# A state-space loop whose three of sixteen input products a block are made by GpSimd and copied into PSUM by ScalarE

## What was changed

Steps 4, 9 and 14 of every block ("shared" steps) get their input in another way. The raw B rows go once to DRAM (a ScalarE copy out of PSUM ahead of the loop, then a store); each shared row is broadcast back by DMA into a buffer (two by turns, in the memory of xn); GpSimd multiplies it by m_du three steps ahead, behind its own product with C; ScalarE copies the result into PSUM; VectorE scans without a product of its own. Step u now uses the PSUM pair 0 or 2 by turns, the product is written over its own input, and put_b of step u+1 waits for the scan of step u-1.

```diff
--- before.py
+++ after.py
@@ -38,6 +38,7 @@
 NEG = -1e30
 QSCALE = float(HD) ** -0.5
 LOG1P_SPLIT = 2.0 ** -8
+SHARED = (4, 9, 14)
 
 
 class Counted:
@@ -96,6 +97,7 @@
         ps = ctx.enter_context(nc.psum_tensor("ps", [128, 8, 512], F32))
         region = {"A": sb("region_a", [128, 48 * 256]), "B": sb("region_b", [128, 48 * 256]),
                   "C": sb("region_c", [128, 64 * 256]), "D": sb("region_d", [128, 4 * 256])}
+        m_brows = nc.dram_tensor("m_brows", (NK * DST, TOK), F32).ap()
         m_rows = [nc.dram_tensor(f"m_rows{k}", (128, TOK), F32).ap() for k in range(NK)]
 
         def view(name, kb, shape, dt=F32, rows=128):
@@ -139,6 +141,8 @@
         m_u = view("C", 32, [NK, TOK])
         m_delta = [view("C", 48 + 4 * i, [B, S]) for i in range(2)]
         m_du = view("C", 56, [TOK])
+        m_braw = view("A", 28, [TOK])
+        m_bb = [xn[:, 4 * i:4 * i + 4, :].rearrange("p t n -> p (t n)") for i in range(2)]
         m_zs = view("C", 60, [TOK])
 
         wq = view("A", 0, [KH, NH * HD])
@@ -223,6 +227,21 @@
 
 
 
+        def shared(u):
+
+            return u % DST in SHARED
+
+        def shared_no(u):
+            return len(SHARED) * (u // DST) + SHARED.index(u % DST)
+
+        def own_products(u):
+
+            return sum(not shared(v) for v in range(u + 1))
+
+        def inputs(u):
+
+            return pair(2 * (u % 2))
+
         PROJ_ORDER = [("low rank", 0), ("B", 0), ("dt", 0), ("x", 0), ("C", 0), ("conv", 0)]
         for k in range(NK):
             if k < NK - 1:
@@ -301,6 +320,8 @@
             for part in range(3):
                 for a in range(2):
                     load(m_sb[32 * part:32 * part + 32, a, :], m_part[part][32 * a:32 * a + 32, :], "ld_sb")
+            sp.wait_ge(sem("m_braw"), 1)
+            sp.dma_start(m_brows, m_braw[0:64]).then_inc(sem("st_brows"), 16)
             store_rows(0)
             for u in range(NK * DST):
                 k, n = u // DST, u % DST
@@ -310,6 +331,13 @@
                     store_rows(k + 1)
                 if u >= 3:
                     sp.wait_ge(sem("m_hc"), u - 2)
+                if u + 4 < NK * DST and shared(u + 4):
+                    j = shared_no(u + 4)
+                    if j == 0:
+                        sp.wait_ge(sem("st_brows"), 16)
+                    if j >= 2:
+                        sp.wait_ge(sem("m_put"), j - 1)
+                    load(m_bb[j % 2], m_brows[u + 4:u + 5].partition_broadcast(128), f"ld_bb{j % 2}")
                 load(m_cb[u % 3], m_rows[k][8 * n:8 * n + 8].partition_broadcast(DST), f"ld_cb{u % 3}")
                 if k == NK - 1 and n >= 2 and n < DST - 2:
                     if n == 2:
@@ -376,6 +405,11 @@
                 if u >= 3:
                     pool.wait_ge(sem("m_y"), u - 2)
                 pool.tensor_tensor(m_hc[u % 3], m_h[u % 3], m_cb[u % 3], ALU.mult).then_inc(sem("m_hc"), 1)
+                if u + 3 < NK * DST and shared(u + 3):
+                    j = shared_no(u + 3)
+                    pool.wait_ge(sem("m_du"), (u + 3) // DST + 1)
+                    pool.wait_ge(sem(f"ld_bb{j % 2}"), 16 * (j // 2 + 1))
+                    pool.tensor_tensor(m_bb[j % 2], m_bb[j % 2], m_du, ALU.mult).then_inc(sem("m_pd"), 1)
                 if n == 4 and k >= 1:
                     gate(k - 1)
                 if k < NK - 1:
@@ -501,6 +535,7 @@
             step_in(0)
             part1(64)
             step_exp(0)
+            act.activation(m_braw[0:64], pair(2)[0:64], ACT.Copy).then_inc(sem("m_braw"), 1)
             step_log(0)
             act.wait_ge(sem("m_pad"), 1)
             lags(0)
@@ -514,6 +549,11 @@
                     act.wait_ge(sem("m_scan"), u - 2)
                 act.activation(m_da[u % 3][:, :, 1:S], m_delta[k % 2][:, :, 1:S], ACT.Exp,
                                scale=a_log[:, k, n:n + 1]).then_inc(sem("m_da"), 1)
+                if shared(u):
+                    j = shared_no(u)
+                    act.wait_ge(sem("m_pd"), j + 1)
+                    act.wait_ge(sem("m_scan"), u - 1)
+                    act.activation(inputs(u), m_bb[j % 2], ACT.Copy).then_inc(sem("m_put"), 1)
                 if k < NK - 1:
                     if n == 2:
                         step_in(k + 1)
@@ -885,11 +925,13 @@
                 if u == 0:
                     pe.wait_ge(sem("m_ax"), 1)
                     pe.wait_ge(sem("ld_sb"), 96)
+                elif u == 1:
+                    pe.wait_ge(sem("m_braw"), 1)
                 else:
-                    pe.wait_ge(sem("m_dbu"), u)
+                    pe.wait_ge(sem("m_scan"), u - 1)
                 for c in range(2):
-                    last = pe.matmul(ps[:, c, :], sel_b[:, u % 32, :], m_sb[:, u // 32, c * HALF:c * HALF + HALF],
-                                     start=True, stop=True)
+                    last = pe.matmul(ps[:, 2 * (u % 2) + c, :], sel_b[:, u % 32, :],
+                                     m_sb[:, u // 32, c * HALF:c * HALF + HALF], start=True, stop=True)
                 last.then_inc(sem("m_b"), 1)
 
             def add_state(u):
@@ -912,7 +954,7 @@
             put_b(0)
             for u in range(NK * DST):
                 k, n = u // DST, u % DST
-                if u + 1 < NK * DST:
+                if u + 1 < NK * DST and not shared(u + 1):
                     put_b(u + 1)
                 if u >= 2:
                     add_state(u - 2)
@@ -1514,17 +1556,22 @@
                 if n == 0:
                     dve.wait_ge(sem("m_u"), k + 1)
                     dve.wait_ge(sem("m_delta"), k + 1)
-                    after(dve.tensor_tensor(m_du, m_delta[k % 2].rearrange("p b t -> p (b t)"), m_u[:, k, :],
-                                            ALU.mult))
-                dve.wait_ge(sem("m_b"), u + 1)
-                if u >= 1:
-                    dve.wait_ge(sem("m_scan"), u)
-                dve.tensor_tensor(pair(2), pair(0), m_du, ALU.mult).then_inc(sem("m_dbu"), 1)
-                dve.wait_ge(sem("m_dbu"), u + 1)
+                    if k >= 1:
+                        dve.wait_ge(sem("m_scan"), u)
+                        dve.wait_ge(sem("m_pd"), len(SHARED) * k)
+                    dve.tensor_tensor(m_du, m_delta[k % 2].rearrange("p b t -> p (b t)"), m_u[:, k, :],
+                                      ALU.mult).then_inc(sem("m_du"), 1)
+                    dve.wait_ge(sem("m_du"), k + 1)
+                if shared(u):
+                    dve.wait_ge(sem("m_put"), shared_no(u) + 1)
+                else:
+                    dve.wait_ge(sem("m_b"), own_products(u))
+                    dve.tensor_tensor(inputs(u), inputs(u), m_du, ALU.mult).then_inc(sem("m_dbu"), 1)
+                    dve.wait_ge(sem("m_dbu"), own_products(u))
                 dve.wait_ge(sem("m_da"), u + 1)
                 if u >= 3:
                     dve.wait_ge(sem("m_hc"), u - 2)
-                dve.tensor_tensor_scan(m_h[u % 3], m_da[u % 3].rearrange("p b t -> p (b t)"), pair(2), 0.0,
+                dve.tensor_tensor_scan(m_h[u % 3], m_da[u % 3].rearrange("p b t -> p (b t)"), inputs(u), 0.0,
                                        ALU.mult, ALU.add).then_inc(sem("m_scan"), 1)
                 if n == 2 and k:
                     skip(k - 1)
```

## The computation

```python
def step(state, inp):
    u, dlt, Bs, Cs = inp
    dA = jnp.exp(dlt.reshape(b, NC, DPG)[..., None] * A_g)
    du = (dlt * u).reshape(b, NC, DPG)
    state = dA * state + du[..., None] * Bs[:, :, None, :]
    y = jnp.einsum('bgdn,bgn->bgd', state, Cs).reshape(b, D_INNER)
    return (state, y)
```

## The kernel as it stood

| | before |
|---|---|
| time, median of 3 | 991.39 us (991.15 to 991.79) |
| profiled execution: its time, its span | 989.19 us, 987.1 us |
| VectorE busy, whole span | 587.8 us (60%) |
| GpSimd busy | 253.0 us (26%) |
| ScalarE busy | 428.9 us (43%) |
| VectorE busy from 60 to 100 us | 38.78 of 40 us |
| GpSimd busy from 60 to 100 us | 32.72 of 40 us |
| ScalarE busy from 60 to 100 us | 17.84 of 40 us |
| TensorE busy from 60 to 100 us | 29.39 of 40 us |
| granted TensorE clock, 60 to 100 / 100 to 140 us | 1.00 / 0.91 |

### Its profile

How to read it: one execution, slowest core, us unless ns; L and a number is a source line. 1 busy time by engine, 2 the same in 40 slices (tenths; PEclk the granted TensorE clock), 3 DMA queues, 4 the chain that set the end, 5 groups by cost and what they waited for, 6 DMA issues and landing times.

```text
span 987.1 us, 12466 instructions
## 1 busy us (share of the span) xinstructions
PE 855.6 (87%) x5135; PEld 519.6 (53%) x5138; DVE 587.8 (60%) x718; ACT 428.9 (43%) x640; POOL 253.0 (26%) x116
## 2 busy tenths in 40 slices
PE   6777887886888999999999999998998989998665
PEld 3233333332454466666666766665884656666423
DVE  3999899999991333324235445538854443345674
ACT  4754555533416555556552212224553222221476
POOL 0278687786730000000000000001049930000000
PEclk9699899998999999999999999999599999999778
DMA  9556455556734000000000420030000000000001
GB/s 314 144 131 168 128 149 140 137 150 180 206 103 171 1 1 1 1 1 2 1 1 1 186 108 1 0 128 2 3 2 1 1 1 1 1 1 1 1 6 38
DMA packets 18456, 64.40 MB, mean 65 GB/s; under 512 B 3008, under 2 KB 4672, under 8 KB 17152
## 3 DMA queue, kind: packets, MB, share of 16 engines
q1 hardware_dynamic: 18400, 63.60, 21.8%
HBM read 60.05 MB, written 3.15 MB: 64 GB/s over the span
## 4 chain that ended last, share of the span: by engine, by line
PE 60%; DVE 24%; ACT 11%; issue 4%; DMA 0%; POOL 0%; DVEq 0%; ACTq 0%
PE ps L1014 11%; PE ps L1102 11%; DVE region_c L1527 10%; DVE ps L1522 6%; PE ps L1177 6%; PE ps L1161 5%; PE ps L1061 3%; PE ps L1083 3%; PE ps L903 3%; PE ps L857 2%; ACT region_c L612 2%; PE ps L1019 2%; PE ps L988 2%; PE ps L1216 1%; PE ps L1072 1%
## 5 line engine op out<-in xcount | busy, mean ns | idle before, releaser
L1102 PE MATMUL ps<-region_c 128*128 128x256 f32 x512 | 123.3, 389 | 2.2 <-ACT region_c L612 2.2
L378 POOL TENSOR_TENSOR region_c<-region_c,region_b 128x1024 f32<-128x1024 f32 x42 | 102.8, 2447 | 80.0 <-DVE region_c L1527 59.8
L1102 PEld LDWEIGHTS ps<-region_c 128*128 128x128 f32 x512 | 100.1, 196 | 39.1 <-issue 24.0
L390 POOL TENSOR_TENSOR x<-x,region_a 128x2048 f32<-128x2048 f32 x1 | 4.5, 4533 | 384.9 <-DVE xn L1441 384.9
L1527 DVE TENSOR_TENSOR_SCAN region_c<-region_c,ps 128x1024 f32<-128x1024 f32 x43 | 98.3, 2286 | 1.5
L903 PE MATMUL ps<-region_c,ident 128*128 128x512 f32 x168 | 86.2, 638 | 6.0 <-DVE region_c L1506 6.0
L1522 DVE TENSOR_TENSOR ps<-ps,region_c 128x1024 f32<-128x1024 f32 x64 | 78.9, 1233 | 9.9 <-PE ps L891 4.9
L1604 DVE COPY region_b<-ps 128x512 f32<-128x512 f32 x32 | 21.3, 688 | 100.3 <-PE ps L1072 100.3
L891 PE MATMUL ps<-region_b,sel_b 96*128 96x512 bf16 x128 | 41.8, 410 | 42.2 <-DVE ps L1522 42.1
L1014 PE MATMUL ps<-xnT,region_c 128*128 128x512 f32 x128 | 61.4, 609 | 4.0 <-ACT region_c L612 4.0
L612 ACT ACTIVATE region_c<-ps 128x512 f32<-128x512 f32 x64 | 34.1, 598 | 67.5 <-PE ps L1083 67.5
(11 more groups left out here) (221 smaller groups left out, 1527.6 us busy)
## 6 DMA issues: line engine op xcount, KB each, us to landing
region_b<-m_rows SPq DMA_DIRECT2D x43, 512.0 KB, 4.5
region_c<-m_rows SPq DMA_DIRECT2D x21, 512.0 KB, 4.6
region_a<-in_x_wo SPq DMA_DIRECT2D x2, 2048.0 KB, 12.3
m_rows<-region_b SPq DMA_DIRECT2D x4, 512.0 KB, 5.2
region_a<-in_x_wq SPq DMA_DIRECT2D x8, 256.0 KB, 4.6
region_b<-in_f_fc SPq DMA_DIRECT2D x1, 2048.0 KB, 8.4
region_b<-in_f_proj SPq DMA_DIRECT2D x1, 2048.0 KB, 12.8
region_a<-in_x_wqT SPq DMA_DIRECT2D x1, 2048.0 KB, 15.7
```

The lines of the kernel that those rows point to most:

```text
L378: pool.tensor_tensor(m_hc[u % 3], m_h[u % 3], m_cb[u % 3], ALU.mult).then_inc(sem("m_hc"), 1)
L1102: last = pe.matmul(tiles2(2 * (it // 4) + t // 2)[:, t % 2, :], o_T[:, a, 128 * t:128 * t + 128], wvo[:, 4 * (it % 4) + a, :], start=(it % ...
```

## A guess before measuring

VectorE was taken to set the loop's pace, 3.66 us a step. Sum: 991.4 - 15.2 - 3.5 + 1.1 + 1.5 = 975.3 us; predicted 975 us, range 970 to 984.

## Measured

Run time went down by 1.0%.

| | before | after |
|---|---|---|
| time, median (lowest to highest) | 991.27 us (991.04 to 991.79) | 980.92 us (978.72 to 984.25) |
| ratio, 95% interval | | 0.9898 (0.9868 to 0.9927) |
| profiled execution: its time, its span | 989.19 us, 987.1 us | 984.25 us, 982.5 us |
| start of the first scan | 37.4 us | 41.0 us |
| loop: start of the first scan to end of the last | 246.9 us | 237.2 us |

The change made the kernel 10.35 us faster; the sum of the forecast gave 16.1 us. The loop is 9.7 us shorter. What stands ahead of it and behind it varies from run to run: a second profile of the kernel before has its first scan at 40.0 us, and over all profiles of this study the rest takes 700.5 to 707.9 us although no kernel changes it.

A forecast was written before the change was run, and what follows sets the result against it.

The forecast's parts named there:

- What leaves VectorE: In the loop, twelve of 64 products leave VectorE, each taking 1.27 us: 15.2 us saved.
- What the second PSUM pair gives: In the loop, TensorE puts B two steps ahead, taking back about 3.5 of 4.9 us that products waited for B.
- What the work on GpSimd costs: Twelve GpSimd products in the loop, off the path; 1.5 us added for ends of blocks and late copies.
- 7.3 us still fits: At step 11, GpSimd's shared input, needing about 5.7 us and some 1.6 us late, still meets its scan.
- The prologue: Ahead of the loop, ScalarE's copy of raw B rows before the logarithm starts the loop about 1.1 us later.
- The way to a slower kernel: GpSimd, 23 operations a block, brings every shared input 2.31 us late: 27.7 us lost, about 1001.5 us; slower: 0.05.

## Afterwards

### Why the prediction was right, and where its sum was off

The forecast was 975 us in a range of 970 to 984 us; 980.92 us was measured. The direction was right, and the reason given holds: VectorE sets the pace of the loop, and work taken off it shortens the loop. With the gain that the forecast did not see undone (a product made to wait for the scan before it, as in the kernel before), the kernel still took 984.51 us, ratio 0.9939 (0.9919 to 0.9959), and the loop was 8.9 us shorter than before. But the size was 16.1 us by the sum and 10.35 us measured, and two terms of the sum were off by more than that difference, in opposite directions. That the time fell into the range owes something to luck: the two errors nearly cancelled.

- **What leaves VectorE: confirmed.** 15.2 us were forecast for twelve products; a shared step (one whose input GpSimd makes) is 3.45 - 2.20 = 1.25 us shorter than an ordinary one, 15.0 us for twelve.
- **What the second PSUM pair gives: mis-sized, and for another reason.** The forecast saw in it only B arriving earlier, and took 3.5 us. In fact a product that writes another pair no longer has to wait for VectorE's own scan before it: a step went from 3.66 to 3.45 us, 0.21 us in each of 63, some 13 us. With that one wait put back into the changed kernel a step took 3.66 us again. B itself did not arrive better: its waits grew from 4.9 to 7.2 us. TensorE stood 4.10 us for the skip term and then ran its sums at the lower clock, and VectorE asked for B earlier.
- **What the work on GpSimd costs: the step that failed.** The forecast asked only whether GpSimd's product would be ready in time for its shared scan, found that "7.3 us still fits", and added 1.5 us. The shared inputs did come in time; the longest wait for one was 0.2 us. But GpSimd, busy for nine tenths of blocks 1 and 2, was still in the middle of its own products when VectorE came to its selection and to delta times u, which read two SBUF tensors as GpSimd's products do. Then VectorE waits for GpSimd's instruction to end: the selection took 3.4 us instead of 1.3, after waiting up to 1.4 us for the polynomial; the first product of a block took 2.1 us instead of 1.2. Selections cost 8.8 us more than before and block starts 4.2 us more. About 10.8 of these 13 us are the longer instructions and the wait for the polynomial; the rest is the wait for the scan that the change puts in front of delta times u (0.2 us a block), and the 0.21 us that these steps did not gain.
- **The main cause of the outcome:** without waits the loop would have become 28 us shorter (0.21 us in each of 63 steps and 1.25 us in each of twelve); VectorE held at selections and block starts, most of it by late GpSimd work, took 13 us of that back, later B and a few small waits 5 to 6 us, and 9.7 us remained. With GpSimd's twelve products left out (a kernel that leaves out their multiplication) and the DMAs and copies kept, the loop took 229.0 us instead of 237.2, so 8.2 us are the price of the products themselves. With eight shared steps instead of twelve it took 232.9 us, and the kernel 976.6 us.
- **The two gains do not add up.** The second pair alone, without any product moved and without the wait in front of delta times u, took 981.19 us (loop 237.9 us); the moved products with the wait for the scan put back gave a loop of 238.0 us; both together took 980.92 us (loop 237.2 us). Without the wait in front of delta times u, both together gave a loop of 236.5 us. Either half by itself shortens the loop by about 9 us, and the other adds 0.8 to 1.4 us to that. What is lost to waits and held instructions grows with VectorE's pace: by the reckoning of the steps 14.0 us before, 18.3 and 22.7 us with one half, 32.6 us with both.
- **The Trainium skill, page "SBUF — State Buffer", section "Who interferes with whom"**, says that a VectorE instruction with two SBUF inputs contends with a GpSimd instruction that reads SBUF, that the shared ports are an exclusive lock for which the order of issue decides who blocks, and that a VectorE instruction with at most one SBUF input, outside the two-port modes, does not contend. The traces agree: 3.38 us for a product that began 0.05 us after GpSimd's, 1.20 us when it began 0.16 us before and GpSimd's took 3.26 us; the products with an input in PSUM took 1.21 us beside a busy GpSimd.
- **The prologue: confirmed, a little short.** 1.1 us were forecast for the additional ScalarE copy ahead of the logarithm; it took 1.01 us, and from the exponential ahead of it to the first scan the profiles with the copy take 1.4 us more in the mean than those without. The start of the first scan itself scatters by more than that.
- **The way to a slower kernel**, each shared input one GpSimd operation too late, did not come about: GpSimd was late, but VectorE felt it elsewhere, in fewer places.

What the runs point to: fewer shared steps (seven), placed where GpSimd has time, no wait for the scan in front of delta times u, and B of step 4 ahead of the sums that wait for the skip term. That version took 975.02 us, ratio 0.9838 (0.9811 to 0.9864) to the kernel before, against 0.9898 (0.9868 to 0.9927) for the change. Open is how far the scatter of a few us outside the loop comes from the granted clock alone; the lowest mean clock, 0.938, goes with the longest rest, 707.9 us, and the highest, 0.958, with 700.5 and 701.8 us, but no run tests it. Open is also how much of GpSimd's lateness in block 0 comes from its wait of 2.99 us for rows of C, and whether the additional B broadcasts in the DMA queue cause that wait.

### What to carry to other kernels

An engine that looks idle over the whole span (GpSimd, 26%) can be nearly full where the work is to go (82% from 60 to 100 us). When work moves there, reckon its lateness step by step, and then look at everything that shares a port or a queue with it, not only at the consumer of the moved work. A double buffer can pay most by a wait that the critical engine had on itself. Two changes that each pay by themselves can pay hardly more together, so measure each alone. And when two engines contend for whole instructions, the order of their starts decides who pays, so a harmless wait of 0.2 us in front of one can cost 2.2 us (a first product of 3.38 instead of 1.20 us).

### What the runs showed of the hardware

- A wait of a VectorE product for the scan right before it costs 0.21 us a step (3.66 against 3.45 us). From the start of the scan to that of the next product it is 2.39 us with the wait and 2.20 us without, though the scan itself lasts 2.29 us; the product is 0.02 us shorter as well. The Trainium skill, page "VectorE: DVE Perf Modes", section "The DRAIN you can't avoid", reports copies for which a semaphore after each cost nothing extra; for this product behind a scan the measurement differs, and decides.
- A predicated copy (the selection) with its operands in SBUF is held by a GpSimd product just as a product is: 1.32 us free, 3.37 us when it started 0.24 us after one of 2.39 us. It ends 1.2 us after GpSimd's.
- Two products of 1024 columns on VectorE and GpSimd that start within 0.2 us of each other, both with two SBUF inputs, take 3.3 to 3.4 us for the one that comes second and 1.2 us (VectorE) or 2.35 us (GpSimd) for the first: close to the sum, not a share each.
